# Fourteen instead of twenty matmuls on zeros at the start, and a last layer norm made by halves with a square root on ScalarE

## The diff under test

The count of matmuls on zeros goes from 20 to 14. In the last norm of the last group, VectorE makes the statistics of each half and aggregates them at once; ScalarE takes `sqrt(var + eps)` of each half; VectorE makes the reciprocal (and for the first half the shift). ScalarE now normalises tiles 0 and 1, and VectorE tiles 2 and 3. GpSimd has no part in it any more. A first `Sqrt` on a tile that nobody reads stands in ScalarE's stream behind the normalisation of the group before. One more memset sets epsilon at the start.

```diff
-WARM, FILLERS = 20, 60
+WARM, FILLERS = 14, 60
...
+        eps_sb = sb("eps_sb", [P, 1])
...
             def last_norms():
                 norm_normalise(NORM_F1[0], PROJ)
                 yield
+                act.wait_ge(eps_set, 1)
+                nc.scalar.activation(warm[:], eps_sb[:].broadcast_to(warm.shape), ACT.Sqrt)
+                act.wait_ge(shift_ready, NORM_F1[1])
+                for k in range(2):
+                    act.wait_ge(mv_half, k + 1)
+                    nc.scalar.activation(var_eps[:, 2 * k:2 * k + 2], mv[:, 2 * k:2 * k + 2, 1], ACT.Sqrt, bias=eps_sb[:])\
+                        .then_inc(std_ready, 1)
                 act.wait_ge(stored, 16)
-                act.wait_ge(shift_ready, NORM_F1[1] + 1)
-                for t in range(2, TILES):
-                    last = nc.scalar.activation(z_sb[:, t, :], SCORE[:, t * P:(t + 1) * P], ACT.Identity,
+                act.wait_ge(last_shift_ready, 1)
+                for t in range(2):
+                    last = nc.scalar.activation(z_sb[:, t, :], PROJ[:, t * P:(t + 1) * P], ACT.Identity,
                                                 scale=rstd[:, t:t + 1], bias=shift[:, t:t + 1])
-                last.then_inc(last_z_ready, 1)
+                last.then_inc(z_ready, 1)
...
                 for k in range(2):
                     dve.wait_ge(tok_ready, n + k + 1)
-                    for t in range(2 * k, 2 * k + 2):
+                    mine = range(2 * k, 2 * k + 2)
+                    for t in mine:
                         nc.vector.bn_stats(stats[:, t, :], (PROJ, SCORE)[k][:, t * P:(t + 1) * P])
-                    yield
-                aggregate()
-                yield
+                    dve.drain()
+                    for t in mine:
+                        last = nc.vector.bn_aggr(mv[:, t, 0:2], stats[:, t, :])
+                    last.then_inc(mv_half, 1)
+                    yield
+                dve.wait_ge(std_ready, 1)
+                nc.vector.reciprocal(rstd[:, 0:2], var_eps[:, 0:2])
+                dve.drain()
+                nc.vector.scalar_tensor_tensor(out=shift[:, 0:2], in0=mv[:, 0:2, 0], scalar=-1.0, in1=rstd[:, 0:2], op0=ALU.mult,
+                                               op1=ALU.mult).then_inc(last_shift_ready, 1)
+                dve.wait_ge(std_ready, 2)
+                nc.vector.reciprocal(rstd[:, 2:TILES], var_eps[:, 2:TILES])
+                yield
+                dve.drain()
                 dve.wait_ge(stored, 16)
-                dve.wait_ge(rstd_ready, n + 1)
-                for t in range(2):
-                    last = nc.vector.tensor_scalar(z_sb[:, t, :], PROJ[:, t * P:(t + 1) * P], mv[:, t, 0:1],
+                for t in range(2, TILES):
+                    last = nc.vector.tensor_scalar(z_sb[:, t, :], SCORE[:, t * P:(t + 1) * P], mv[:, t, 0:1],
                                                    rstd[:, t:t + 1], ALU.subtract, ALU.mult)
-                last.then_inc(z_ready, 1)
+                last.then_inc(last_z_ready, 1)
                 yield
...
+            nc.vector.memset(eps_sb[:], EPS_LN).then_inc(eps_set, 1)
...
             def last_norms():
-                for g in range(GROUPS):
-                    norm_rstd(NORM_F1[g])
-                    yield
+                norm_rstd(NORM_F1[0])
+                yield
```

More of the change, by code:

```diff
@@ L150 @@
     "mXmXmWWWWWAWnnnWWnWWnWFFFFFWWFFBFFFFFFFFFWCWFFFFFFWWCCCFCFCCWCCCCCCFCCWCFCFFCFFFFDFFFWFFFXXDWFDDDDDD"
-    "FDFDDDDDDLDDWFLLFFDLLFFFLLFFFFFFFNFFFFFFFFFN"
+    "FDFDDDDDDLDDWFLLFFDLLFFFLLFFFFFFFNFFFFFFFFF"
 )
@@ L300, in build @@
         y_ready, tok_ready, stats_ready = sem("n_y_ready"), sem("n_tok_ready"), sem("n_stats_ready")
+        mv_half, std_ready, last_shift_ready = sem("n_last_mv"), sem("n_last_std"), sem("n_last_shift")
+        eps_set = sem("n_eps_set")
         rstd_ready, shift_ready = sem("n_rstd_ready"), sem("n_shift_ready")
```

## What the kernel has to compute

```python
def _layernorm(x, axis=-1, eps=1e-05):
    m = jnp.mean(x, axis=axis, keepdims=True)
    v = jnp.var(x, axis=axis, keepdims=True)
    return (x - m) / jnp.sqrt(v + eps)

x = L0_attn_hidden_states                 # (32, 256, 128) float32
x = _layernorm(x + _L0_attn_ref(x, ...))  # linear attention, 16 heads, with 4 memories
x = _layernorm(x + _L0_ffn_ref(x, ...))   # 8 experts of 256, the top 2 of a token, 2 shared
x = _layernorm(x + _L1_attn_ref(x, ...))  # causal softmax attention, 8 heads of 128
x = _layernorm(x + _L1_ffn_ref(x, ...))   # 32 experts of 64, grouped top 8, 1 shared
return x
```

## Baseline

| what | value |
|---|---|
| time, median of 3 runs | 323.13 us (322.9 to 324.4) |
| the profiled execution's own time | 323.46 us |
| its span, slowest core | 321.6 us (cores: 319.3 to 321.6) |
| mean granted TensorE clock, by core | 0.993 to 0.997 |
| TensorE matmuls busy | 308.7 us, 96% of the span |
| VectorE busy | 242.6 us, 75% |
| ScalarE busy | 173.0 us, 54% |
| GpSimd busy | 178.1 us, 55% |
| chain that ended last, by engine | TensorE 74%, VectorE 15%, ScalarE 2%, GpSimd 2%, DMA 2%, issue 3% |

### Profiler output for the unedited kernel

How to read it: one execution, slowest core, us unless ns; L and a number is a source line. 1 busy time by engine, 2 the same in 40 slices (tenths; PEclk the granted TensorE clock), 3 DMA queues, 4 the chain that set the end, 5 groups by cost and what they waited for, 6 DMA issues and landing times.

```text
span 321.6 us, 5350 instructions; the slowest of 8 cores (319.3 to 321.6 us)
## 1 busy us (share of the span) xinstructions
PE 308.7 (96%) x1593; PEld 237.6 (74%) x1593; DVE 242.6 (75%) x694; ACT 173.0 (54%) x424; POOL 178.1 (55%) x188
## 2 busy tenths in 40 slices
PE   8889999999999999999999999999999999999991
PEld 8657885658876677888988775568889877667760
DVE  1697996959789787974676799788766367898883
ACT  3336455653374346578878352556887745433441
POOL 0034467646863532768558360495586788359831
PEclk9999999999999999999999999999999999999997
DMA  3690233380320017220000000666110000066402
GB/s 80 184 355 1 67 99 85 65 253 10 82 85 0 0 38 185 110 67 0 2 1 2 1 0 8 156 202 184 35 35 3 0 2 0 8 182 215 128 1 65
DMA packets 13152, 24.08 MB, mean 75 GB/s; under 512 B 2036, under 2 KB 3444, under 8 KB 12868
## 3 DMA queue, kind: packets, MB, share of 16 engines
q1 hardware_dynamic: 12708, 23.41, 25.4%
q10 hardware_dynamic: 416, 0.33, 0.4%
HBM read 23.05 MB, written 0.69 MB: 74 GB/s over the span
## 4 chain that ended last, share of the span: by engine, by line
PE 74%; DVE 15%; issue 3%; ACT 2%; POOL 2%; DMA 2%; DVEq 1%; POOLq 0%; ACTq 0%
PE bank L336 14%; PE bank L338 14%; PE bank L337 14%; PE bank L799 8%; PE bank L730 4%; PE bank L718 3%; PE bank L823 2%; PE bank L690 2%; PE bank L732 2%; PE bank L555 2%; PE bank L617 2%; DMA raw<-in_w_l 2%; DVE hid L1419 1%; DVE scratch L1255 1%; POOL rstd L1493 1%
## 5 line engine op out<-in xcount | busy, mean ns | idle before, releaser
L1528 POOL TENSOR_TENSOR hid<-hid,row_w 128x512 f32<-128x512 f32 x63 | 83.8, 1344 | 38.0 <-DVE hid L1425 26.3
L1023 ACT ACTIVATE hid<-bank 128x512 f32<-128x512 f32 (+1 forms) x74 | 44.1, 598 | 69.8 <-PE bank L338 60.3
L336 PE MATMUL bank<-x_hi,ffn_hi 128*128 128x512 f32 x146 | 68.9, 472 | 0.2 <-DVE hid L1427 0.2
L1419 DVE SCALAR_TENSOR_TENSOR hid<-hid,bank 128x512 f32<-128x512 f32 (+1 forms) x74 | 50.4, 681 | 16.5 <-ACT hid L1023 16.2
L338 PE MATMUL bank<-x_hi,ffn_lo 128*128 128x512 f32 x146 | 57.5, 394 | 0.0
L337 PE MATMUL bank<-x_lo,ffn_hi 128*128 128x512 f32 x146 | 57.2, 392 | 0.0
L799 PE MATMUL bank<-hid,ffn_dn 128*128 128x512 f32 (+1 forms) x92 | 46.6, 595 | 0.0
L1425 DVE TENSOR_TENSOR hid<-bank,hid 128x512 f32<-128x512 f32 x64 | 43.9, 686 | 2.2 <-PE bank L338 1.0
L1516 POOL TENSOR_TENSOR scratch<-scratch 128x128 f32<-128x128 f32 x64 | 31.5, 517 | 25.4 <-DVE scratch L1399 25.3
L336 PEld LDWEIGHTS bank<-x_hi,ffn_hi 128*128 128x128 f32 x146 | 27.5, 188 | 15.3 <-issue 7.9
L337 PEld LDWEIGHTS bank<-x_lo,ffn_hi 128*128 128x128 f32 x146 | 27.6, 189 | 8.6 <-issue 5.0
(11 more groups left out here) (211 smaller groups left out, 656.9 us busy)
## 6 DMA issues: line engine op xcount, KB each, us to landing
row_w<-cw_dram SPq DMA_DIRECT2D x64, 128.0 KB, 3.5
raw<-in_w_ffn SPq DMA_DIRECT2D x18, 256.0 KB, 3.4
row_w<-cw_dram SPq DMA_DIRECT2D x16, 256.0 KB, 7.5
ffn_dn<-in_w_dn SPq DMA_DIRECT2D x1, 1280.0 KB, 10.6
raw<-in_w_l SPq DMA_DIRECT2D x3, 384.0 KB, 5.9
ffn_dn<-in_w_dn SPq DMA_DIRECT2D x1, 1088.0 KB, 14.1
late_sb<-in_late SPq DMA_DIRECT2D x1, 696.0 KB, 6.5
resid<-in_xT SPq DMA_DIRECT2D x2, 256.0 KB, 4.4
```

The source lines that it names most:

```text
L336: nc.tensor.matmul(out_, w_hi, m_hi, start=start, stop=False, **more)
L1023: nc.scalar.activation(hid[k, n % HELD, :], f_bank(n, 0)[k, :], ACT.Tanh, scale=0.5).then_inc(th_ready, 1)
L1419: nc.vector.scalar_tensor_tensor(out=h, in0=h, scalar=1.0, in1=f_bank(n, 0)[k, :], op0=ALU.add, op1=ALU.mult).then_inc(s_ready, 1)
L1528: nc.gpsimd.tensor_tensor(h, h, row_w[:, row, :], ALU.mult).then_inc(w_ready, 1)
```

## Timing with the edit

The kernel now needs 0.54% less time.

The kernel became faster: the ratio of its time to that of the kernel before is 0.9946, with a 95% interval of 0.9932 to 0.9961. The median of 17 runs is 321.8 us against 323.46 us for 17 runs of the kernel before (323.13 us was the median of its first three). Of 323.1 us, the ratio takes 1.75 us (1.3 to 2.2). One of the 17 runs of each kernel took 363 us, in a slower state of the chip, and the ratio leaves both out.

The account below looks back on a forecast made before the run. The prediction took a chain of waits to bound the kernel, with the zeros in front and the last norm at the end both on it. 323.13 - 1.0 - 1.0 = 321.1 us, range 319.8 to 322.6 us.

Parts of the forecast that it names:

- two gains of 1.0 us: One in front from fewer matmuls on zeros, one in the last norm at the end, both on the chain of waits.
- The end: Last norm: VectorE starts its two tiles at about 317.4 and ends at 318.2 against 319.23 us, a gain of 1.0 us.
- halving and the exchange of engines: Last norm: aggregation by halves through at about 316.7 us, then square root and reciprocal of some 0.2 us each replace GpSimd's power.
- The table load for the square root: ScalarE near the end: loading the Sqrt table costs 1.28 us once and falls into its idle 5.58 us.
- The gain by fewer zeros in front: Kernel start: twelve records fewer give about 1.2 us on core 1, 0.8 to 1.2 us on others; 1.0 us at the end.
- the limit by the operands: First projections, core 1: real work can start near 7.0 us and needs wl_lo at 7.54 us, capping the gain at about 1.2 us.
- what is gained at the first product reaches the end: Middle stages: chained TensorE and VectorE work, no fixed transfer, so most of the front gain arrives: 1.0 us.
- The strongest way to the other side: Start: TensorE idles for operands, gets half its clock, costing about 4 us, ending near 325 us; slower by over 0.5%: 0.07.

## Looking back

### Why the prediction was right, and where it was off

The main cause of the measured 1.75 us (1.3 to 2.2) is that two waits on the path got shorter, one at each end. At the end, GpSimd's power of 1.01 us gave way to a square root of 0.30 us and a reciprocal of 0.17 us, and the small operations around it went too. Behind the last aggregation the chain to the last store's issue became about 1.3 us shorter: 0.51 us by the power, 0.44 us by two small VectorE operations, with their handoff, that are gone, 0.30 us by a shift that the last normalisation no longer waits for, and 0.08 us by VectorE making that normalisation (0.73 us) in place of ScalarE (0.81 us). The aggregation itself ends 0.18 us later. In all, the stretch from the last transposes to the end of the span went from 6.91 to 5.97 us. In front, fewer zeros let the first real product start earlier. With the new norm alone the kernel took 0.9979 of the time before (0.9967 to 0.9991), and with the 14 zeros alone 0.9982 (0.9969 to 0.9995).

- The forecast was 321.1 us, two gains of 1.0 us. The ratio gives 323.13 x 0.9946 = 321.4 us, and the median was 321.8 us. Direction and range held. The sum had 0.25 us too much gain, which lies within the interval.
- The end was forecast at 1.0 us, by VectorE's last tiles ending 1.0 us sooner. The last store is issued 1.14 us sooner on every core (3.40 against 4.54 us after the last transposes), and 0.20 us of it is lost behind that, because the end comes 2.57 us after the issue and not 2.37 us. Net 0.94 us. The forecast left out this second piece, which nearly cancelled its error in the first; that the end came out so close is luck to that extent.
- The forecast took halving and the exchange of engines as one. They aren't equal. With the exchange on four tiles at once, the last store is issued 3.63 us after the last transposes; with the halves and GpSimd keeping its power, after 4.12 us; with both, after 3.40 us. To the end of the span halving adds 0.15 us to the exchange (6.12 against 5.97 us), and the exchange adds 0.43 us to the halves (6.40 against 5.97 us).
- The table load for the square root (1.28 us, once) was forecast to hide in ScalarE's idle time. It did: on core 7 of the new kernel it runs from 312.47 to 313.75 us, and the first square root that needs it starts at 315.76 us.
- The gain by fewer zeros in front was the mis-sized term. It was put at 0.8 to 1.2 us at the first product, 1.0 us of it at the end of the kernel. The first product came 0.62 us earlier in the profiled executions, and 0.8 us when the 32 core traces with 14 zeros are pooled against the 16 with 20 (6.79 against 7.61 us); the kernel with the zeros cut alone was 0.6 us faster (0.2 to 1.0). The forecast had read the limit by the operands from one core of one execution. The other cores of that trace gave less already: on cores 2 and 6 the first product came at 6.89 and 7.61 us and `wl_hi`, the first operand, was ready at 6.59 and 7.25 us, so that at most 0.3 and 0.4 us could be gained there. `wl_hi` is ready anywhere between 5.2 and 7.4 us, another time on each core in each execution, and where it is late the cut brings little: three of eight cores waited for it with 14 zeros.
- That what is gained at the first product reaches the end was right: the stretch from there to the last transposes has a mean of 306.05 us before and 306.03 us after. Its scatter of about 1 us up and down, from core to core, blurs which core ends last, and leaves a few tenths open either way.
- The strongest way to the other side was that TensorE would idle for its operands and be granted half its clock, at a cost of about 4 us. With 14 zeros this did not happen, although cores 2, 4 and 7 idled for 1.1 to 1.2 us: the granted clock stayed at 1.00 there, and the 256-column products run at full pace, 0.12 us apart; in none of the 32 core traces with 14 zeros is there a loss of pace in the first projections. It was nearer than its chance of 0.07 told. With 8 zeros, the clock fell to 0.50 on four cores, for about 10 us on three of them and 7 us on the fourth, and three more cores began at half pace. The first product began 0.4 us earlier than with 14, the stretch behind it took 2.5 us more on average and 4.1 us on the worst core, where the forecast had put 4 us, and the ratio was 1.0030 (1.0017 to 1.0044). With none it was 1.0067 (1.0047 to 1.0087). That 8 zeros would do as well as 14 because the operands bind, as I had expected before running it, was wrong, and wrong for the reason that the prediction had named. The Trainium skill (TensorE: Matmul & The Clock Gate, section "What's actually happening") says that "the default state is throttled, and activity releases the throttle"; the run with no zeros agrees, as the half pace fell on the first products of every core. With 8 zeros only three cores show that; on the four others the first products ran at full pace and the clock fell behind them.

### What to carry to other kernels

A short dependent chain at the end of a kernel is read instruction by instruction: there, an engine that needs 1.01 us for 4 columns where two others need 0.47 us together is worth replacing, and a split in halves must shorten the path to the last store to be worth anything. Idle work that holds TensorE's clock has an optimum with a cliff on one side: from 20 to 14 zeros gained 0.6 us, from 14 to 8 lost 2.7 us (0.9946 to 1.0030). Counts between 8 and 14 and between 14 and 20 were not run, so where the best one lies is not shown. Read such a margin from all cores of several executions, since the arrival of the input moves by 2 us, and the slowest core sets the time.

### What the runs showed of the hardware that was not expected

- The record of the granted clock doesn't tell of the first half pace. With no zeros every core shows 0.994 to 0.998, and 1.00 in the first stretches, while its first products start 0.21 us apart instead of 0.12 us. The pace of the rows is the surer witness there. Where the column does show a fall, as on core 5 with 8 zeros between 8 and 10 us, the rows agree with it. The Trainium skill (TensorE: Matmul & The Clock Gate, section "Seeing it yourself") warns that the trace's clock events have been seen to be unreliable and asks for a cross-check; by this case the cross-check is needed for the start of a kernel.
- A short idle time can be followed by the low clock or not. With 8 zeros core 1 idled for 1.06 us ahead of its first product, and its granted clock was 0.50 from 8 to 14 us; core 7 with 14 zeros idled for 1.07 us and kept 1.00. Ahead of the idle time, the first had worked 3.5 us on zeros and the second 5.0 us, so the idle time alone doesn't decide. Nor do the two together: core 3 with 8 zeros worked 3.7 us on them, idled for 0.9 us and lost nothing, where core 4 of the same run, after as much work, idled for 0.6 us and began at half pace. What decides is not shown.
- GpSimd's power took 1.01 us on 128x4 and 0.70 us on 128x2 elements, ScalarE's square root 0.30 us on either.
- Two stores of the same size from two queues end later when they are issued close together: 2.56 us from the last issue on ScalarE's queue to the end of the span, with 0.15 us between the two issues (core 0 of the kernel after), against 2.36 us with 0.34 us between them (core 7 of the kernel before) and 2.24 to 2.32 us with 0.55 us between them (the kernel with GpSimd's power by halves). That the closeness is the cause was not tested.
